# Linear attention between two expert layers: a later TensorE warm-up, and another order of VectorE, ScalarE and TensorE work

### What does this kernel compute?

```python
x = L0_attn_a_x                                   # (2, 2048, 128) float32
x = x + mamba(layernorm(x))                       # selective scan
x = x + moe(layernorm(x))                         # expert layer, 8 experts
x = x + attention(layernorm(x))                   # linear attention: the change lies here
x = x + moe(layernorm(x))                         # the same expert layer again

def attention(x, wq, wk, wv, wo):
    Q, K, V = x @ wq.T, x @ wk.T, x @ wv.T
    energy = einsum('bnd,bne->bde', K, V)
    context = einsum('bnd,bde->bne', Q, energy) * sqrt(3 / 64)
    return context @ wo.T

def moe(xf):                                      # each expert picks the tokens that it takes
    vals, idx = top_k(((tanh(xf @ gate_w.T) + 1) * 0.5).T, k)
    o = experts(layernorm(xf[idx]))               # 128 -> 512 -> gelu -> 128
    return xf.at[idx].add(o * vals)
```

### What does the change do?

A new semaphore `settled` is raised by SyncE once all scatter-adds have landed, just ahead of the reloads; the warm-up waits for it (before, it waited for a semaphore that GpSimd raises behind the last scatter in its list) and has 14 rounds instead of 20. VectorE inverts parts 0 and 1 before it measures part 2, and copies the first Gram matrix after the last part is inverted instead of ahead of the last aggregation. TensorE issues output groups 5 and 6 ahead of the first turned group and group 7 ahead of the second, and ScalarE takes turned groups 0 and 1 each behind its own quarter of normalising instead of both behind the second.

```diff
@@ -1235,7 +1235,7 @@
     return room
 
 
-def mixture(nc, X, ident, room, front, name, dst, first_use, reloaded, gate_w, ln_gamma, ln_beta, fc1s, b1s,
+def mixture(nc, X, ident, room, front, name, dst, first_use, settled, reloaded, gate_w, ln_gamma, ln_beta, fc1s, b1s,
             fc2s, b2s):
 
     E, FF, DM = fc1s.shape
@@ -1358,6 +1358,8 @@
             sp.wait_ge(loaded, 16 * 4)
         for r in range(2):
             sp.wait_ge(scattered[r], 16 * KT * TWO)
+        if settled is not None:
+            sp.sem_inc(settled, 1)
         for (first, end), landed in zip(RELOADS, reloaded):
             sp.dma_start(X[:, first:end, :],
                          dst[first * P:end * P, :].rearrange("(i p) d -> p i d", p=P)
@@ -1728,7 +1730,7 @@
     return sync, gpsimd, scalar, vector, tensor, load
 
 
-def attention(nc, ctx, X, ident, eps, room, front, x_loaded, wq, wk, wv, wo):
+def attention(nc, ctx, X, ident, eps, room, front, settled, x_loaded, wq, wk, wv, wo):
 
     HD, DM = wq.shape
     BATCH = 2
@@ -1762,11 +1764,10 @@
     mix = sb("mix", [P, BATCH, DM])
 
     MAKERS = "apap" * 2 + "apappapp" * 3
-    WARM = 20
+    WARM = 14
     assert RELOADS[-1][1] == TILES == len(MAKERS)
 
     loaded = sem("loaded")
-    late = sem("late")
     measured = sem("measured")
     aggregated = sem("aggregated")
     std_done = sem("std_done")
@@ -1789,7 +1790,6 @@
             sp.dma_start(out, what).then_inc(loaded, 16)
 
     def gpsimd(pool):
-        pool.sem_inc(late, 1)
         for n, (first, end) in enumerate(RELOADS):
             pool.wait_ge(ln_ready, n + 1)
             for i in range(first, end):
@@ -1848,13 +1848,18 @@
         last_part = len(RELOADS) - 1
         measure(0)
         aggregate(0)
-        for n in range(1, last_part + 1):
+        measure(1)
+        invert(0)
+        aggregate(1)
+        invert(1)
+        measure(2)
+        aggregate(2)
+        for n in range(3, last_part + 1):
             measure(n)
             invert(n - 1)
-            if n == last_part:
-                take_gram(0)
             aggregate(n)
         invert(last_part)
+        take_gram(0)
         link_copy(0, 0)
         link_copy(0, 1)
 
@@ -1926,12 +1931,11 @@
         normalise(4)
         for g in range(4, NB):
             take_turned(g)
-        for q in range(3):
+        for q, groups in enumerate(((0,), (1,), (2, 3))):
             front["root"](act, q)
             front["normalise"](act, "a", QT * q, QT * (q + 1))
-            if q:
-                for g in (2 * q - 2, 2 * q - 1):
-                    front["take"](act, "a", g, front["bank_of"](g))
+            for g in groups:
+                front["take"](act, "a", g, front["bank_of"](g))
         front["root"](act, 3)
         front["normalise"](act, "a", 3 * QT, 4 * QT)
         for g in (4, 5):
@@ -1946,7 +1950,7 @@
             pe.transpose(psum[:, SMALL, n * HD:(n + 1) * HD], kv_w[:, n, :],
                          ident[0:HD, 0:HD]).then_inc(small_turned, 1)
         pe.transpose(psum[0:HD, SMALL, 2 * HD:2 * HD + DM], o_w[:], ident[:]).then_inc(small_turned, 1)
-        pe.wait_ge(late, 1)
+        pe.wait_ge(settled, 1)
         for _ in range(WARM):
             pe.matmul(psum[:, CHAIN, 0:P], ident[:], ident[:], start=True, stop=True)
 
@@ -2002,15 +2006,13 @@
             if n < 3:
                 output(n)
         pe.wait_ge(linked, 10)
-        output(3)
-        output(4)
+        for g in range(3, 7):
+            output(g)
         pe.wait_ge(fT_ready, NB)
         turn(0)
-        output(5)
+        output(7)
         turn(1)
-        output(6)
         front["gate"](pe, 0)
-        output(7)
         for g in range(2, NB + 1):
             if g < NB:
                 turn(g)
@@ -2060,13 +2062,14 @@
         with ExitStack() as rest:
             room = room_of(nc, rest, early, E, FF, DM, TILES)
             reloaded = [nc.alloc_semaphore(f"reloaded{n}") for n in range(len(RELOADS))]
+            settled = nc.alloc_semaphore("settled")
             home_2 = {"f_at": lambda i: room["f"][:, i, :], "f_T": room["f_T"], "psum": room["psum"]}
             front_2 = front_of(nc, front_tiles(nc, rest, "f2", TILES, T // J), "f2", X, home_2, eps,
                                (4, 5, 7, 6, 4, 5, 7, 6), 3, early["gate_pad"], "apaapaap" * 3 + "apdapdad",
                                "aaaaaadd")
-            first = mixture(nc, X, ident, room, front_1, "f1", between, True, reloaded, **experts)
-            middle = attention(nc, rest, X, ident, eps, room, front_2, reloaded, **linear)
-            second = mixture(nc, X, ident, room, front_2, "f2", out.rearrange("b l d -> (b l) d"), False, (),
+            first = mixture(nc, X, ident, room, front_1, "f1", between, True, settled, reloaded, **experts)
+            middle = attention(nc, rest, X, ident, eps, room, front_2, settled, reloaded, **linear)
+            second = mixture(nc, X, ident, room, front_2, "f2", out.rearrange("b l d -> (b l) d"), False, None, (),
                              **experts)
             block = rest.enter_context(nc.Block(no_gpsimd_drain=True))
             SYNC, GPSIMD, SCALAR, VECTOR, TENSOR, LOAD = range(6)
```

### What does the profiler show before the change?

One profiled execution on the slowest core, in us unless ns is written; L12 is line 12 of the kernel. 1 busy time (PEld: TensorE's weight loads), 2 busy tenths in 40 slices (PEclk: granted clock), 3 DMA queues, 4 the chain that ended last, 5 costly groups with the idle time before them and its releaser, 6 DMA issues. The chain is left out here.

```text
span 809.4 us, 11505 instructions
## 1 busy us (share of the span) xinstructions
PE 620.1 (77%) x3787; PEld 466.7 (58%) x3787; DVE 558.1 (69%) x1004; ACT 505.5 (62%) x1020; POOL 613.6 (76%) x447
## 2 busy tenths in 40 slices
PE   7859998799997999967877825999476861589842
PEld 4437676487675876756656614766356750466531
DVE  5488989989898898999989598333114569822210
ACT  2478899877997879987897376424112369122400
POOL 6059999989999899998999491778863235378875
PEclk8969999899998999989999955899786995589976
DMA  6065755646555475565643084523324004153332
GB/s 158 9 189 170 246 184 161 233 158 234 183 190 181 157 236 184 162 213 179 234 161 130 0 253 107 156 38 43 41 26 114 1 1 111 27 148 42 41 36 26
DMA packets 71147, 104.52 MB, mean 129 GB/s; under 512 B 15561, under 2 KB 49138, under 8 KB 71090
## 3 DMA queue, kind: packets, MB, share of 16 engines
q1 hardware_dynamic: 59138, 93.58, 36.3%
q0 software_dynamic: 11264, 8.66, 8.1%
q10 hardware_dynamic: 688, 1.57, 0.7%
HBM read 90.12 MB, written 13.63 MB: 128 GB/s over the span
## 5 line engine op out<-in xcount | busy, mean ns | idle before, releaser
L416 POOL TENSOR_TENSOR product<-state,c_all 128x1024 f32<-128x1024 f32 x128 | 301.2, 2388 | 16.6 <-DVE state L735 12.8
L947 PE MATMUL m_psum<-ident,product 128*128 128x128 f32 x1024 | 137.9, 281 | 11.0 <-DVE state L735 5.8
L947 PEld LDWEIGHTS m_psum<-ident,product 128*128 128x128 f32 x1024 | 118.4, 145 | 33.3 <-issue 15.4
L735 DVE TENSOR_TENSOR_SCAN state<-decay,carry,m_psum 128x1024 f32<-128x1024 f32 x56 | 129.5, 2337 | 6.7 <-issue 4.1
L735 DVE TENSOR_TENSOR_SCAN state<-decay,m_psum 128x1024 f32<-128x1024 f32 x56 | 125.9, 2277 | 9.1 <-PE m_psum L971 3.7
L527 ACT ACTIVATE drive_T<-dtu_T,b_T 128x128 f32<-128x128 f32 x416 | 129.9, 393 | 1.1 <-PE m_psum L971 1.0
L549 ACT ACTIVATE decay<-dt,decay_rate 128x1024 f32<-128x1024 f32 x112 | 126.7, 1142 | 5.7 <-DVE state L735 4.1
L1460 ACT ACTIVATE f_f_T<-f_psum,f_b_T 128x512 f32<-128x512 f32 x64 | 44.0, 688 | 134.5 <-PE f_psum L1719 134.5
L1401 POOL DMA_INDIRECT f_got<-f_table,f_tokens x64 | 65.3, 1020 | 57.0 <-DVE f_tokens L1570 41.2
L841 PE MATMUL m_psum<-xn_T,w_tap 128*128 128x512 f32 (+2 forms) x128 | 69.8, 659 | 16.9 <-DVE dt L680 15.2
L971 PE MATMUL m_psum<-ident,drive_T 128*128 128x128 f32 x544 | 72.6, 277 | 9.3 <-DVE state L735 9.0
(11 more groups left out here) (263 smaller groups left out, 1094.1 us busy)
## 6 DMA issues: line engine op xcount, KB each, us to landing
c_all<-cb_dram SPq DMA_DIRECT2D x128, 512.0 KB, 4.1
b_all<-cb_dram SPq DMA_DIRECT2D x16, 512.0 KB, 4.9
f_table<-f_rows SPq DMA_DIRECT2D x2, 2176.0 KB, 11.5
X<-in_L_attn_a_x SPq DMA_DIRECT2D x4, 512.0 KB, 7.7
f_w_raw<-in_L_ffn_fc2s SPq DMA_DIRECT2D x1, 2048.0 KB, 17.2
between<-f_f SPq DMA_DIRECT2D x1, 2048.0 KB, 9.4
out<-f_f SPq DMA_DIRECT2D x1, 2048.0 KB, 10.5
X<-between SPq DMA_DIRECT2D x3, 512.0 KB, 7.3
```

The lines of the kernel that those rows point to most:

```text
L416: pool.tensor_tensor(product[:, n % RING, :], state[:, n % RING, :], c_all[:, n % RING, :], ALU.mult).then_inc(product_ready, 1)
L735: dve.tensor_tensor_scan(state[:, n % RING, :], flat(pair(n)) if alone else decay[:, n % RING, :], lone_drive[:, made(n, "lone") % LONES, ...
L947: last = pe.matmul(psum[:, Y + i // BT, i % BT * P:(i % BT + 1) * P], product[:, n % RING, i * P:(i + 1) * P], ident[:], start=(s == 0 and ...
```

### What were the times without the change?

| what | us |
| --- | --- |
| median of 3 runs (lowest to highest) | 810.22 (809.87 to 812.38) |
| the profiled execution's own time | 811.1 |
| its span in the profile | 809.4 |
| busy in the span: TensorE matmul, VectorE, ScalarE, GpSimd | 620.1, 558.1, 505.5, 613.6 |
| the stage of the change (reload of `X` to tanh) | 612.15 to 664.84 |

### What was predicted before the run?

No engine was taken as full: VectorE, ScalarE and TensorE hand tiles around, and TensorE's clock decides who waits. Gains of 0.7 us (opening) and 1.5 us (end) sum to 2.2 us, from 810.22 to 808.0 us, between 805.2 and 810.8.

### What happened to the run time?

The edit hardly moved the run time (-0.29%).

| kernel | median us (lowest to highest, runs) | ratio (95% interval) |
| --- | --- | --- |
| before | 809.99 (806.94 to 812.39, 22) | 1 |
| changed | 808.45 (805.31 to 811.32, 22) | 0.9971 (0.9958 to 0.9984) |

The changed kernel is faster by 0.29% by the ratio, with the interval 0.16% to 0.42%; of 810 us that is 2.3 us (1.3 to 3.4). The two medians in the table lie 1.5 us apart. Its profiled execution took 810.57 us, span 808.8 us.

What follows compares the result with a forecast made beforehand.

Steps and rivals of the forecast that it cites:

- The total: Whole kernel: from 810.22 to 808.0 us, a gain of 2.2 us, between 805.2 and 810.8 us.
- within 0.3%: Whole kernel: time within 0.3% of before, chance 0.49; faster by over 0.3% had 0.43, slower 0.08.
- The opening, counted with 0.7 us: Token parts after the reloads: later warm-up runs first parts at 2.4 GHz; clock probably falls again, then nothing gained; 0.7 us.
- a possible 2.2 us: Token parts after the reloads: if TensorE's clock stays up, the last group ends about 2.2 us earlier.
- The reason given for the idle time: After part 1: part 2 still waits for its reload, so TensorE idles some 3 us and the clock probably falls.
- VectorE's inversion for the last part: Before the last aggregation: Gram copy moved away, VectorE's 2.16 us wait goes, of which ScalarE's copies leave about 0.8 us.
- The closing part, counted with 1.5 us: End of the stage: VectorE's 2.51 us wait for output group 7 goes by early issue; net 1.5 us.
- what slow gates give back: End of the stage: gates and transposes behind output group 7, perhaps at 1.2 GHz, return up to 2 us.
- The strongest way to the other side: Opening and closing: TensorE, thinned out, drops to 1.2 GHz in both and works off its backlog late, for 811 us.

### Why was the prediction right?

The main cause of the measured gain (ratio 0.9971, 0.9958 to 0.9984, about 2.3 us) is, by the traces, the new order at the end of the changed stage: TensorE issues the last output groups ahead of the gate products, and ScalarE copies the first two turned groups each behind its own quarter of normalising. With it the closing part, from output group 3 to the tanh of the gate scores, took 21.91 us instead of 23.40 where TensorE's clock fell in it, and about 20.3 instead of 21.89 where it stayed up, so 1.5 us less at either clock. The rest comes from the opening, from the issue of the reloads to the first small product of the second batch, in which the tokens come back in five parts, are measured and normalised, and TensorE transposes them and sums their Gram matrices: it took 23.69 to 23.84 us in three executions with the old warm-up and VectorE order, and with the new ones 0.35 us less where the clock fell ahead of the third part and 1.2 us less where it did not. The whole stage took 52.31 us in the kernel before, and 50.47 and 49.57 us in two executions of the changed one.

- **The total.** Forecast was a gain of 2.2 us, to 808.0 us; measured were 808.45 us, a gain of 2.3 us by the ratio and of 1.5 us between the medians. The 0.29% lies just inside the outcome "within 0.3%", which had the larger chance (0.49), and its interval reaches over both sides of that border. That the sum came so close is in part luck, as the terms show.
- **The opening, counted with 0.7 us** as a likely nothing and a possible 2.2 us. The clock's part of the mechanism held: with the warm-up moved behind the landed scatter-adds the first two parts ran at 2.4 GHz, TensorE then idled 2.51 us ahead of the third, and the clock fell to 1.2 GHz. It gave 0.35 us. The reason given for the idle time missed: the third part was not waiting for its reload. In four of five profiles with the new opening VectorE measured it with no such wait, and in the fifth the wait was 0.54 us. TensorE waited for VectorE, which in both executions of the changed kernel measured the fourth part first and so inverted the third 1.1 us after its root was ready. The possible 2.2 us were too many: with the gap filled by unread matmuls the last Gram matmul came 1.8 us earlier than before, not 2.2. That the clock falls in this gap was rightly called probable only: in another execution TensorE idled 3.14 us there and the clock stayed up.
- **VectorE's inversion for the last part, expected some 0.8 us earlier** of the 2.16 us that VectorE had waited for the Gram matrix. From the issue of the reloads it came at 16.26 us instead of 17.23, 0.97 us earlier; the old wait became one of 2.58 us for ScalarE's root, which stood behind ScalarE's copies, as expected. But this did not bring the end nearer by as much: TensorE was busy in every microsecond from 624 to 634 in the changed kernel and from 622 to 634 in the kernel before, and its last Gram matmul moved by 0.35 us. From the third part on TensorE needed 10.24 us where the clock fell and 8.78 where it stayed up.
- **The closing part, counted with 1.5 us:** a wait of 2.51 us of VectorE for output group 7 that goes, less what slow gates give back. Its sum held, 1.49 us between the first profiles of the two kernels, but both terms were larger than counted: measured from the first small product of the second batch VectorE's last addition came 3.08 us earlier, and the gates at 1.2 GHz (one took 2.07 us) gave 1.6 us of it back instead of about 1. That they cancelled is luck. And the wait of 2.51 us was not all order: with the old order and the clock kept up by unread matmuls it was 0.99 us, so 1.5 us of it was the clock.
- **What was missed.** The small products between opening and closing were left out of the sum. They took 5.13 us in the kernel before and in the first profile of the changed kernel, but 6.67 us in another execution of the changed kernel, in which the clock fell there: 1.5 us lost in a stretch whose instructions the change leaves alone.
- **The strongest way to the other side,** the clock down in both stretches for 811 us, was wrongly priced: in the first profile of the changed kernel the clock fell in both, and the stage was still 1.84 us shorter than before.

The Trainium skill's page "TensorE: Matmul & The Clock Gate", section "What's actually happening", says that the chip's watch over TensorE's activity runs free and does not start anew with the kernel. The traces agree: the same list of instructions kept the clock up through 3.14 us of idle time in one execution and lost it in 2.51 us in another. Its section "HAM oscillation — how this bites in real kernels" tells of work that starts cold after each wait for a transfer. The traces agree in part: the third part of the changed kernel started cold in one of two executions (5 to 7 matmuls per us at 1.2 GHz against 12 at 2.4), but behind a wait for VectorE's work; in the other, where a wait of 0.54 us for the reload was part of the gap, it started at 2.4 GHz.

What stays open: how often the clock falls in which stretch, since each kernel left one or two traces, and so how the 2.3 us divide between opening and closing on the average. The kernel with only the new warm-up and VectorE order measured 0.9972 (0.9949 to 0.9995), the one with only the new order of output groups and copies 0.9969 (0.9946 to 0.9991); their sum would be twice the change, and the intervals are too wide to say more. The kernel before was traced once, so whether it meets the clock at other places in other executions is not known either. And whether inverting the third part ahead of measuring the fourth would close part of the gap was not tried.

### What carries over to other kernels?

A warm-up ahead of a stage pays only as far as TensorE is fed behind it: making the first parts faster opened a gap of 2.51 us ahead of the third. Eight rounds of unread matmuls in that gap took 1.5 us off the opening against the execution in which the clock fell there, and 0.6 us against the one in which it stayed up; the two kernels that had them measured 0.9946 and 0.9969, so a further gain of the whole kernel over the changed one (0.9971) is not shown. Before a gap is put down to a transfer, look at what the engine that feeds TensorE was doing: here it was measuring the next part. A wait behind TensorE at 1.2 GHz holds two things, the order of the list and the clock; fill the idle time with unread matmuls to see them apart before pricing the order: a wait of 2.51 us became 0.99 us in that way, with the order as it was. Where executions of one kernel spread by 5 us, compare the stage from an event that the change leaves alone to the next such event.

### What did the runs show that was not expected?

- Where the clock falls is not a property of the list of instructions: with the same list in the closing part the clock fell in the first profile of the changed kernel (0.50 at 652, back by 658) and not in three others (a second execution, the kernel with the new closing order alone, and the kernel with unread matmuls between the second part and the third). The fall cost 1.6 us there.
- Order and clock added up almost exactly in the closing part: 23.40 us with the old order where the clock fell, 21.89 with the old order and the clock up, 21.91 with the new order where it fell, 20.32 with both. In a fifth case, the old order with the clock down at other points, it was 23.75 us.
- The part of the kernel ahead of this stage, in which the change moves only the warm-up, varied by 5.4 us between profiles (610.87 to 616.31 us to the issue of the reloads), more than twice the gain.
